# Expert rows gathered from token order through slot lists worked out on PE, in place of row scatters

## The chip, the cores and the metric

The kernel runs on one core of one Trainium2 chip. Its time is the device time of one execution in microseconds (us). The core has five engines that run beside each other and hand work over by semaphores: PE (matmuls and transposes), DVE (vector work), ACT (activations, copies with a scale), POOL (GpSimd) and SP, which here only issues DMAs. Indirect DMAs, whose row numbers come from a list in SBUF, are issued by POOL.

## The reference

Eight images of 256 tokens with 256 channels go through one block: a modulated layer norm, linear attention with decay, a residual, a second modulated layer norm, and a mixture of 64 experts with a shared expert. The part that the change touches, cut down:

```python
x = x + ga * attention(layernorm(x) * (1 + ca) + sa)
h = layernorm(x) * (1 + cb) + sb                 # (8, 256, 256)
x = x + gb * ffn(h)
# ffn: E, K, H, F = 64, 6, 256, 96; CAP = 48
t = h.reshape(-1, H)
topk_w, topk_ids = grouped_topk(t @ gate_w, bias)  # 6 of 64 experts, from 4 of 8 groups
order = argsort(topk_ids.reshape(-1))
pos = place of each (token, choice) within its expert; valid = pos < CAP
buf = zeros((E, CAP + 1, H)).at[expert, slot].set(t[tok])[:, :CAP]
out = (silu(buf @ w_gate) * (buf @ w_up)) @ w_down        # per expert
y = segment_sum(out[expert, pos] * valid * weight, tok)
ffn = y + silu(t @ ws_gate) * (t @ ws_up) @ ws_down
```

The 48 places of an expert are for the whole run, in the order of the tokens: the first images fill most of them.

## The kernel before, in words

Each engine has a program of its own, written out by hand in straight line, with a wait in front of each step that needs another engine. Three stages follow each other.

The **token steps** s = 0 to 9 are pipelined over images: step s does the attention of image s (`norm1_*`, `mask`, `values`, the projection), the second norm, router logits and the shared expert's first half of image s−1 (`norm2_rows`, `norm2_transpose`, `gate_up`), and the router's positions and slots and the shared expert's output of image s−2 (`positions`, `slots`, `shared_out`). In the last steps the parts that have no image left fall away.

- DVE computes the choice of experts (g_sum, g_pick, e_val, sel), then the weights, then with `slots` the row in a table of 4096 slots (64 per expert; `slot_ix`) of each of a token's six choices. A choice that got no place points outside the table.
- POOL computes powers (`power`: reciprocal roots of variances), the second norm's scale and shift (`norm2_rows`, which makes h2s and then h2row, the row that PE transposes), and with `dispatch` the row scatters: for each image 12 indirect DMAs (2 tiles, 6 choices), each of 128 rows of 336 floats. A row holds the 256 channels, the 64 weights of the token and the slot keys. They write `rows_dram`, which SP has filled with zeros at the start (`st_zero`), so that empty slots read as zero. The scatters of image s−3 are spread over POOL's step s.
- SP loads weights and the second norm's tables (`load_mod` into mod_b, one image ahead), in the order of its program.

The **pair stage** handles the 64 experts as 32 pairs (128 slots each), pipelined over q. SP reads the rows of two pairs at a time from `rows_dram` once all scatters have landed. PE transposes the rows of pair q+1, does gate and up of pair q, transposes the hidden tile of pair q−1 and does down for q−2. ACT scales each result by its slot's weight (`wcols`, copied out of the row by DVE). DVE finds out from the keys in the row which (token, choice) the slot belongs to (`larger`, `rank`, `y_rows`); POOL (`put`) settles with a small addition (`settle`) and scatters the 128 result rows to `y_dram`, which has been filled with zeros. Four result buffers (`OBUF`) go round; `e_free` says that one is free.

The **y stage** reads the six result rows of each token back from `y_dram`, sums them and adds them to what `shared_out` left.

Of the kernel before, what the change touches and what calls it, by code (L numbers as in the profile page):

```python
# [27 lines left out]
TKEY = KEYS + 8  # L28
ROWW = 336
# [34 lines left out]
def adaln_attention_moe(nc, x, qkv_w, qkv_norm_w, proj_w, proj_norm_w, norm_w, s, gate_w, bias,  # L64
                        w_gate, w_up, w_down, ws_gate, ws_up, ws_down, c, wmod, out):
    with ExitStack() as ctx:
# [3 lines left out]
        def sem(name):  # L70
# [3 lines left out]
        rows_dram = nc.dram_tensor("rows_dram", [ROWS, ROWW], F32, kind="Internal").ap()  # L74
# [13 lines left out]
        slot_key = sb("slot_key", [P, PAIRS])  # L88
        token_key = sb("token_key", [P, B * NT])
# [35 lines left out]
        hT = sb("hT", [P, KC, N])  # L125
        hsq = sb("hsq", [P, KC, N])
# [22 lines left out]
        h2s = sb("h2s", [P, NT, C])  # L149
        h2row = [sb(f"h2row{i}", [P, NT, ROWW]) for i in range(HBUF)]  # L150
# [13 lines left out]
        e_rep = sb("e_rep", [P, NT, E])  # L164
# [8 lines left out]
        key = sb("key", [P, NT, E])  # L173
        slot_ix = [sb(f"slot_ix{i}", [P, NT, 8], U32) for i in range(HBUF)]
        s_exp = sb("s_exp", [F, N])
        s_gu = sb("s_gu", [F, N])
        s_h = sb("s_h", [F, N])
        sh_g = sb("sh_g", [P, NT, C])

# [20 lines left out]
        e_h = [h2s[:, i, 0:F] for i in range(NBUF)]  # L200
        e_ht = [s_h[:, 0:P], s_h[:, P:N]]
        e_out = ([oT[:, i].rearrange("p j t -> p (j t)") for i in range(NT)]
                 + [osq[:, i].rearrange("p j t -> p (j t)") for i in range(OBUF - NT)])
# [25 lines left out]
        ld_projw ld_shared ld_modb0 ld_modb1 ld_gb e_free st_fill ld_y0 ld_y1  # L229
        ld_y2 ld_y3 st_mod st_zero st_rows0 st_rows1 st_rows2 st_put0 st_put1  # L230
# [42 lines left out]
        def _(sp):  # L273
# [82 lines left out]
        def _(pool):  # L356
# [126 lines left out]
            for s in range(B):  # L483
                step(s)
# [870 lines left out]
```

## Time and profile before

| | us |
|---|---|
| median of 3 runs | 442.98 |
| lowest, highest | 439.25, 451.26 |
| the profiled execution | 442.4 |
| its span in the profile | 440.7 |
| busy: PE | 300.1 (68%) |
| busy: DVE | 265.2 (60%) |
| busy: POOL | 185.8 (42%) |
| busy: ACT | 93.9 (21%) |

All durations below are from the one profiled execution, whose time is that of the table; starts are counted from the beginning of its span, so 1.7 us of the execution lie outside. No engine is busy all the time. The token steps reach to the last scatter at 313.74, the pair stage from 318.96 to about 395, the y stage to the end. In the rows that follow, "out<-in" are the tiles written and read, L is a line of the kernel before, and a bracket at the end of a row says how long the engine stood idle before and what ended that.

### The profile page before, as it was taken

How to read it: one execution, taken by the hardware profiler on the slowest of the kernel's cores; microseconds unless marked ns; L12 is line 12 of the kernel's file. 1: busy time of each engine (PE TensorE's matmuls, PEld its weight loads, DVE VectorE, ACT ScalarE, POOL GpSimd, SP SyncE). 2: the span in 40 equal slices, each digit the busy share in tenths (PEclk: the TensorE clock that was granted, in tenths of full speed). 3: DMA queues.
4: the chain of work that ended last, by engine and by line, in shares of the span. 5: the costliest groups of instructions: out<-in, count | busy, mean ns of one | idle time of the engine just before them, and what ended most of it. 6: DMA issues, size and time to landing. Idle time of an engine off the chain costs nothing.

```text
span 440.7 us, 6937 instructions
## 1 busy us (share of the span) xinstructions
PE 300.1 (68%) x2382; PEld 223.2 (51%) x2382; DVE 265.2 (60%) x1069; ACT 93.9 (21%) x245; POOL 185.8 (42%) x247
## 2 busy tenths in 40 slices
PE   3595968959729759869689581500099999843854
PEld 3463856848618648758568460300055555412643
DVE  3557073786576777759756868421077675723674
ACT  5230413304204204113133010000034333430000
POOL 5110111132644665566555646777425554650000
PEclk9698695998978977968959995655589999975999
DMA  6922999999924114014014000000289997119992
GB/s 187 333 91 71 284 385 285 282 291 223 364 80 161 65 52 142 22 38 151 6 39 147 5 4 4 5 3 2 71 286 280 265 281 186 40 44 396 414 415 100
DMA packets 63337, 71.62 MB, mean 163 GB/s; under 512 B 7893, under 2 KB 58721, under 8 KB 63302
## 3 DMA queue, kind: packets, MB, share of 16 engines
q1 hardware_dynamic: 41782, 51.05, 39.2%
q10 hardware_dynamic: 15376, 15.47, 10.1%
q0 software_dynamic: 6144, 4.66, 3.6%
q8 instruction: 19, 0.31, 0.3%
q14 instruction: 16, 0.13, 0.1%
HBM read 46.29 MB, written 40.93 MB: 198 GB/s over the span
## 4 chain that ended last, share of the span: by engine, by line
PE 34%; issue 16%; POOL 15%; DVE 15%; DMA 14%; ACT 3%; another core or an unknown queue 2%; SPq 1%; POOLq 0%; ACTq 0%; DVEq 0%
POOL rows_dram L426 8%; DMA y_dram<-oT,y_rows 7%; DMA egu<-y_dram 4%; PE ps_o L1198 4%; PE ps_a L1102 3%; DVE scm L815 3%; PE ps_c L1225 3%; PE ps_b L1216 2%; PE ps_s L1304 2%; POOL h2s L436 2%; POOL h2row L440 2%; PE ps_o L1194 2%; PE ps_a L1206 2%; PE ps_b L1111 2%
## 5 line engine op out<-in xcount | busy, mean ns | idle before, releaser
L426 POOL DMA_INDIRECT rows_dram<-h2row,slot_ix x96 | 95.2, 991 | 45.9 <-issue 18.1
L410 POOL TENSOR_TENSOR rstd<-ve,half_exp 128x2 f32<-128x2 f32 x15 | 11.2, 750 | 90.7 <-DVE ve L648 90.7
L815 DVE TENSOR_TENSOR scm<-ps_s,decay 128x2048 f32<-128x2048 f32 x16 | 36.6, 2286 | 16.7 <-PE ps_s L1177 11.4
L1206 PE MATMUL ps_a<-ident,h2row 128*128 128x128 f32 x32 | 8.5, 417 | 40.7 <-POOL h2row L440 40.7
L1304 PE MATMUL ps_s<-egu,x 128*64 128x192 f32 x256 | 29.4, 351 | 0.1
L1198 PE MATMUL ps_o<-scm,v_eo 128*32 128x128 f32 x512 | 25.7, 346 | 4.0 <-DVE scm L815 3.9
L523 ACT ACTIVATE h2T<-ps_a 128x512 f32<-128x512 f32 x8 | 4.8, 597 | 104.0 <-PE ps_a L1206 104.0
L1015 DVE TENSOR_TENSOR egu<-egu 128x1536 f32<-128x1536 f32 x8 | 14.1, 1756 | 21.0 <-DMA egu<-y_dram 21.0
L1206 PEld LDWEIGHTS ps_a<-ident,h2row 128*128 128x128 f32 x32 | 5.3, 203 | 41.7 <-POOL h2row L440 41.7
L1330 PE MATMUL ps_a<-egu,ident 128*128 128x256 f32 x48 | 14.0, 452 | 17.8 <-DVE egu L1015 17.8
L1293 PE MATMUL ps_a<-ident,h2row 128*128 128x128 f32 x12 | 3.4, 372 | 28.4 <-DMA h2row<-rows_dram 28.4
L1225 PE MATMUL ps_c<-h2T,ws_gu 128*96 128x256 f32 x64 | 21.8, 504 | 0.0
L821 DVE TENSOR_SCALAR r_den<-r_exp 128x128 f32<-128x128 f32 x8 | 1.8, 226 | 32.8 <-ACT r_exp L586 32.8
L1330 PEld LDWEIGHTS ps_a<-egu,ident 128*128 128x128 f32 x48 | 10.5, 225 | 21.1 <-issue 13.8
L1102 PE MATMUL ps_a<-hT,w_qkv 128*128 128x256 f32 x64 | 19.0, 448 | 3.0 <-ACT hT L546 3.0
L1198 PEld LDWEIGHTS ps_o<-scm,v_eo 128*32 128x32 f32 x512 | 16.2, 134 | 9.3 <-issue 8.4
L1160 PE MATMUL ps_c<-w_proj,oT 128*128 128x256 f32 x64 | 15.8, 389 | 7.2 <-ACT v_eo L523 5.8
L414 POOL TENSOR_TENSOR pool_pad<-half_exp 128x1 f32<-128x1 f32 x40 | 8.0, 200 | 28.9 <-ACT oT L523 23.8
L1304 PEld LDWEIGHTS ps_s<-egu,x 128*64 128x64 f32 x256 | 16.7, 141 | 5.8 <-DVE x L980 0.9
L605 ACT ACTIVATE z<-ps_s 128x96 f32<-128x96 f32 x32 | 7.9, 247 | 54.9 <-PE ps_s L1304 54.2
L504 POOL DMA_INDIRECT y_dram<-oT,y_rows x16 | 15.9, 994 | 8.3 <-issue 5.0
L980 DVE COPY x<-ps_a 128x256 f32<-128x256 f32 x16 | 6.7, 419 | 20.7 <-PE ps_a L1293 20.7
(225 smaller groups left out, 747.0 us busy)
## 6 DMA issues: line engine op xcount, KB each, us to landing
y_dram<-y_zeros ACTq DMA_DIRECT2D x8, 1536.0 KB
egu<-y_dram SPq DMA_DIRECT2D x16, 768.0 KB, 10.0
egu<-in_L_ffn_w_gate SPq DMA_DIRECT2D x16, 384.0 KB
egu<-in_L_ffn_w_up SPq DMA_DIRECT2D x16, 384.0 KB
ed<-in_L_ffn_w_down SPq DMA_DIRECT2D x16, 384.0 KB
rows_dram<-y_zeros SPq DMA_DIRECT2D x1, 5376.0 KB, 28.1
mod_b<-mod_dram SPq DMA_DIRECT2D x8, 384.0 KB
pre<-in_L_attn_x SPq DMA_DIRECT2D x8, 256.0 KB, 6.4
```

What stands on the lines that cost most here:

```text
L410: g.tensor_tensor(out_, in_, half_exp[:, which], ALU.pow).then_inc(S[done], 1)
L426: g.indirect_dma_start(out=rows_dram, out_offset=bass.IndirectOffsetOnAxis(ap=slot_ix[b % HBUF][:, tile, j:j + 1], axis=0), in_=h2row[b % ...
L504: g.indirect_dma_start(out=y_dram, out_offset=bass.IndirectOffsetOnAxis(ap=y_row[w][:, 0:1], axis=0), in_=e_out[n], in_offset=None, bounds ...
L815: v.tensor_tensor(scm[:].rearrange("p r j q t -> p (r j q t)"), ps_s[:].rearrange("p r n -> p (r n)"), decay[:].rearrange("p r j q t -> p ...
L1015: v.tensor_tensor(y[:, :, 0:3], y[:, :, 0:3], y[:, :, 3:6], ALU.add).then_inc(S["y_half"], 1)
L1102: last = mm.matmul(ps_a[:, N * j:N * j + N], w_qkv[:, k, P * j:P * j + P], hT[:, k], start=(k == 0), stop=(k == KC - 1))
L1160: last = mm.matmul(ps_c[:, C * i:C * i + C], oT[:, i, k], w_proj[:, k], start=(k == 0), stop=(k == KC - 1))
L1198: last = mm.matmul(dst[32 * r:32 * r + 32], vq, scm[:, r, j, q], start=(q == 0 and not tile), stop=(q == 1), skip_group_check=True)
L1206: last = mm.transpose(ps_a[:, N * j + T * i:N * j + T * i + T], h2row[b % HBUF][:, i, P * j:P * j + P], ident[:])
L1225: last = mm.matmul(ps_c[0:F, N * g_:N * g_ + N], ws_gu[:, k, g_], h2T[:, k], start=(k == 0), stop=(k == KC - 1))
L1304: last = mm.matmul(e_gups[n][rows].rearrange("p (g f) -> p g f", f=F), xt[n][:, k, rows], egu[:, slot // 2, :, 2 * (slot % 2) + half, k], ...
L1330: last = mm.matmul(ysum[b % 2][:, C * i:C * i + C], ident[:], y[:, i, j], start=(j == 0), stop=(j == 2))
```

## The change

The rows of the slots are no longer scattered by token. Each image's h2row tile (256 channels and 64 weights, 320 floats a row) is stored by SP in token order to `h2_dram`, which has one more row of zeros for empty slots. Which token stands in which slot is worked out in SBUF: slot numbers are split into 128 places (low bits) and 32 pairs (high bits). DVE makes for each of the 12 choices of an image a mask over the 32 pairs, times the token's row and times a key of its tile and choice (`hot`, bf16). ACT makes for each choice a ramp over the 128 places, relu(place + 1 − low) (`ramps`, in the memory of hT and hsq). PE multiplies ramps by masks and sums over tokens and choices (`invert`), DVE adds this up over images (`add_picks`). At the end one matmul with a table of second differences (`unramp`) turns the ramps into single places, and DVE (`indices`) makes the lists of tokens (`tok_ix`) and of result rows (`y_ix`) from it. POOL then gathers the rows of each pair with one indirect DMA (`get`), 14 of them ahead, and issues gathers and result scatters by turns. Result buffers are 14 instead of 4, and the row scatters, their zero fill, the keys in the rows and DVE's part in the pair stage that read them go. h2s is written in place over z2. Some semaphores are merged; where they are waited for is the same.

```diff
--- before.py
+++ after.py
...
-            sp.dma_start(rows_dram.rearrange("(p r) c -> p (r c)", p=P).rearrange("p (a n) -> p a n", n=C),
-                         spread(y_zeros[:], 1, ROWS * ROWW // P // C)).then_inc(S["st_zero"], 16)
             sp.wait_ge(S["q_tp"], 2)
+            sp.wait_ge(S["c_const"], 10)
+            sp.dma_start(h2_dram[B * N:HROWS].rearrange("o (a n) -> (o a) n", n=E), y_zeros[0:KEYS // E, 0:E]
+                         ).then_inc(S["st_none"], 16)
...
+            def store_h2(b):
+                sp.wait_ge(S["w_ready"], b + 1)
+                sp.dma_start(h2_v[b], h2row[b % HBUF][:]).then_inc(S[f"st_h{b % HBUF}"], 16)
+
             for b in range(2, B):
                 sp.wait_ge(S["h2_ready"], b - 1)
                 load_mod(b)
-
-            for i in range(HBUF):
-                sp.wait_ge(S[f"st_rows{i}"], 16 * ((B - 1 - i) // HBUF + 1) * NT * TOPK)
-            def load_rows(d, buf):
-                sp.dma_start(row_bufs[buf], rows_v[d]).then_inc(S[f"ld_xr{buf}"], 16)
...
+                store_h2(b - 2)
+            store_h2(B - 2)
+            store_h2(B - 1)
...
@@ gpsimd
-            def dispatch(b, lo, hi):
...
+            for i in range(HBUF):
+                pool.wait_ge(S[f"st_h{i}"], 16 * ((B - 1 - i) // HBUF + 1))
+            pool.wait_ge(S["st_none"], 16)
+            pool.wait_ge(S["ix_ready"], 1)
+            settle(0)
+
+            def get(q):
+                seen(pool, S["xtp"], q + 1 - XBUF)
+                seen(pool, S["wcol_ready"], q + 1 - XBUF)
+                g.indirect_dma_start(out=xr[q % XBUF], out_offset=None, in_=h2_dram,
+                                     in_offset=bass.IndirectOffsetOnAxis(ap=tok_ix[:, q:q + 1], axis=0),
+                                     bounds_check=last_row, oob_is_err=False).then_inc(S[f"ld_xr{q % XBUF}"], 16)
+
+            def put(q):
+                pool.wait_ge(S["ix_ready"], 2)
+                pool.wait_ge(S["e_evac"], q + 1)
+                g.indirect_dma_start(out=y_dram, out_offset=bass.IndirectOffsetOnAxis(ap=y_ix[:, q:q + 1], axis=0),
+                                     in_=e_out[q % OBUF], in_offset=None, bounds_check=last_y,
+                                     oob_is_err=False).then_inc(S[f"st_put{q % OBUF // 2}"], 16)
+
+            for q in range(AHEAD):
+                get(q)
             pool.wait_ge(S["st_fill"], 16 * B)
...
             for q in range(PAIRS):
-                put(q, q % OBUF, q % WBUF, 16 * ((q + 1) // OBUF) if q >= OBUF - 1 else None)
+                put(q)
+                if AHEAD + q < PAIRS:
+                    get(AHEAD + q)
...
@@ scalar
+            def ramps(b):
+
+                act.wait_ge(S["slots_ready"], b + 1)
+                seen(act, S["v_done"], min(b + 4, B))
+                seen(act, S["inv_done"], b)
+                for n in range(NT * TOPK):
+                    last = a.activation(ramp[:, n], neg_t[:], ACT.Relu, scale=-1.0, bias=lo_up[:, n:n + 1])
+                last.then_inc(S["ramp_ready"], 1)
...
+                if s >= 3:
+                    ramps(s - 3)
                 if has_prev:
                     act.wait_ge(S["h2t_done"], s)
...
@@ vector, slots(b)
                 for i in range(NT):
-                    last = v.max(h2row[b % HBUF][:, i, KEYS:TKEY], key[:, i])
+                    last = v.max(key_top[:, i], key[:, i])
...
+                v.tensor_scalar(slot_u[:], key_top[:, :, 0:TOPK], -1.0, float(ROWS), ALU.mult,
+                                ALU.add).then_inc(S["slot_step"], 1)
+                v.tensor_scalar(lo_u[:], slot_u[:], P - 1, None, ALU.bitwise_and).then_inc(S["slot_step"], 1)
+                v.tensor_scalar(hi_u[:], slot_u[:], 7, None, ALU.logical_shift_right).then_inc(S["slot_step"], 1)
...
+                v.tensor_scalar(lo_up[:], lo_u[:].rearrange("p i j -> p (i j)"), -1.0, 1.0, ALU.mult,
                                 ALU.add).then_inc(S["slots_ready"], 1)
+                v.tensor_scalar(hi_neg[:], hi_u[:].rearrange("p i j -> p (i j)"), -1.0, None,
+                                ALU.mult).then_inc(S["slot_step"], 1)
...
+                v.tensor_tensor(hot[:, :, 0], spread(neg_t[:, 0:PAIRS], 1, NT * TOPK), spread(hi_neg[:], 2, PAIRS),
+                                ALU.is_equal).then_inc(S["slot_step"], 1)
+                v.tensor_tensor(hot[:, :, 1], hot[:, :, 0], spread(pick_key[:, b], 2, PAIRS), ALU.mult
+                                ).then_inc(S["hot_ready"], 1)
+                v.tensor_scalar(hot[:, :, 0], hot[:, :, 0], row_ix[:, 0:1], None, ALU.mult).then_inc(S["hot_ready"], 1)
...
@@ tensor
+            def invert(b):
+
+                seen(pe, S["attn_ready"], min(b + 3, B))
+                seen(pe, S["picks_added"], b)
+                pe.wait_ge(S["ramp_ready"], b + 1)
+                pe.wait_ge(S["hot_ready"], 2 * b + 2)
+                for n in range(NT * TOPK):
+                    last = mm.matmul(ps_c[:, P:P + 2 * PAIRS], ramp[:, n], hot[:, n].rearrange("p a q -> p (a q)"),
+                                    start=(n == 0), stop=(n == NT * TOPK - 1))
+                last.then_inc(S["inv_done"], 1)
...
+                if s >= 3:
+                    invert(s - 3)
                 if has_prev:
                     norm2_transpose(s - 1)
```

On POOL, from the last image's second norm to the first result scatter, the order was (h2row and slot_ix have three buffers, pool_pad is the tile of the settling add):

```order
L440 TENSOR_TENSOR h2row1<-h2s,mod_b1 128x2x256
L426 DMA rows_dram<-h2row2,slot_ix2 4096x336 x8
L414 TENSOR_TENSOR pool_pad<-half_exp 128x1
L426 DMA rows_dram<-h2row0,slot_ix0 4096x336 x12
L414 TENSOR_TENSOR pool_pad<-half_exp 128x1
L426 DMA rows_dram<-h2row1,slot_ix1 4096x336 x12
L414 TENSOR_TENSOR pool_pad<-half_exp 128x1
L504 DMA y_dram<-oT,y_rows 12288x256
```

On the same engine, from the same place, it is now (scm, decay and the h2row buffers hold the gathered rows):

```order
L427 TENSOR_TENSOR h2row1<-z2,mod_b1 128x2x256
L417 TENSOR_TENSOR pool_pad<-half_exp 128x1
L471 DMA scm<-h2_dram,tok_ix 128x320 x6
L471 DMA decay<-h2_dram,tok_ix 128x320 x6
L471 DMA h2row0<-h2_dram,tok_ix 128x320 x2
L478 DMA y_dram<-oT,y_ix 12288x256
L471 DMA h2row1<-h2_dram,tok_ix 128x320
```

The 32 row scatters between the second norm and the pair stage are gone, and 14 gathers of 128 rows stand there, followed by result scatters and gathers by turns without an add between them.

On DVE, from the last image's slot list to the first expert pair, the order was:

```order
L922 TENSOR_TENSOR key<-keep,row_key 128x128 [waits slot_step]
L635 MEMSET pad 128x1 [waits slot_step]
L926 MAX h2row<-key 128x8 x2
L929 COPY h2row<-token_key 128x2 [waits slot_step]
L930 TENSOR_SCALAR slot_ix<-h2row 128x16
L908 TENSOR_TENSOR sh_g<-ps_b,gb_all 128x512 [waits ld_gb,dn_done]
L911 TENSOR_TENSOR pre<-sh_g,x_1 128x512 [waits sh_gated]
```

On DVE it is now, from the same maxima to the sum over images:

```order
L913 MAX key_top<-keep 128x8 x2
L916 TENSOR_SCALAR slot_u<-key_top 128x12 [waits slot_step]
L919 TENSOR_SCALAR lo_u<-slot_u 128x12 [waits slot_step]
L920 TENSOR_SCALAR hi_u<-slot_u 128x12
L923 TENSOR_SCALAR lo_up<-lo_u 128x12 [waits ramp_ready,slot_step]
L926 TENSOR_SCALAR hi_neg<-hi_u 128x12 [waits slot_step]
L930 TENSOR_TENSOR hot<-neg_t,hi_neg 128x12x32 [waits inv_done,slot_step]
L933 TENSOR_TENSOR hot<-hot,pick_key 128x12x32 [waits slot_step]
L936 TENSOR_SCALAR hot<-hot,row_ix 128x12x32 [waits hot_ready]
L895 TENSOR_TENSOR sh_g<-ps_b,gb_all 128x512 [waits ld_gb,dn_done]
L898 TENSOR_TENSOR pre<-sh_g,x_1 128x512 [waits sh_gated]
L945 TENSOR_TENSOR picks<-picks,ps_c 128x64 [waits picks_added,inv_done]
```

Between the slot numbers and sh_g eight operations stand where two stood, and behind `pre` comes a wait for PE's inversion.

## Rows read from the trace of the kernel before

**Rows 1.** The chain that ended last: start us, us, what.
```profile
313.74 1.97 DMA rows_dram<-h2row,slot_ix
...
315.90 2.61 DMA h2row<-rows_dram
...
392.86 2.38 DMA y_dram<-osq,y_rows
```
**Rows 2.** Busy times by stretch: us, engines with counts, PE's clock, DMA share, GB/s.
```profile
277.59:281.46 3.87, 2.63 (x8) 1.52 (x6) 3.39 (x22) 0.48 (x2) 2.95 (x4) 0.76 0.05 11
281.46:298.05 16.59, 1.50 (x8) 0.92 (x8) 5.36 (x41) 0.00 (x0) 12.97 (x14) 0.54 0.03 3
299.50:318.90 19.40, 0.00 (x0) 0.00 (x0) 0.00 (x0) 0.00 (x0) 11.70 (x13) 0.50 0.13 34
```
**Rows 3.** The line of the row scatters: duration ns min/median/max.
```profile
L426 POOL DMA_INDIRECT rows_dram<-h2row,slot_ix x96: 966/973/1212, 108.6 to 313.7; - x96
```
**Rows 4.** The timeline of PE in the pair stage: start us, us, instructions.
```profile
330.04 0.51 PE L1293 MATMUL ps_a<-ident,scm 128*128 128x128 f32 x2
...
332.12 0.50 PE L1293 MATMUL ps_b<-ident,scm 128*128 128x128 f32 x2
```
**Rows 5.** Step 3's residual, SP's first weight load, and the page's row of the fill.
```profile
123.86 0.88 DVE L800 SCALAR_TENSOR_TENSOR x<-ps_c,fac,mod_b 128x256 f32<-128x256 f32 x2 [4.10 <-DMA mod_b<-mod_dram]
...
42.31 21.95 SPq L312 DMA_DIRECT2D egu<-in_L_ffn_w_gate  x1
...
rows_dram<-y_zeros SPq DMA_DIRECT2D x1, 5376.0 KB, 28.1
```
**Rows 6.** The timeline of DVE and POOL around the second norm of step 5.
```profile
187.62 0.74 DVE L654 TENSOR_SCALAR z<-x,mv,rstd 128x256 f32<-128x256 f32 x2 [0.36 <-POOL rstd L410]
...
188.78 1.28 POOL L436 TENSOR_TENSOR h2s<-z,mod_b 128x512 f32<-128x512 f32 x1
```
**Rows 7.** DVE's choice and slot list, in step 5 and for the last image.
```profile
190.48 0.28 DVE L917 SCALAR_TENSOR_TENSOR keep<-ps_c,sel 128x128 f32<-128x128 f32 x1
...
203.41 0.18 DVE L837 TENSOR_TENSOR g_sum<-g_top 128x16 f32<-128x16 f32 x1
...
208.05 0.42 DVE L891 TENSOR_SCALAR h2row<-w_raw,w_rec 128x64 f32<-128x64 f32 x2
...
281.46 0.17 DVE L837 TENSOR_TENSOR g_sum<-g_top 128x16 f32<-128x16 f32 x1
...
285.12 0.17 DVE L853 TENSOR_SCALAR g_pick<-g_rep 128x16 f32<-128x16 f32 x1 [2.31 <-remote]
...
298.05 0.68 DVE L908 TENSOR_TENSOR sh_g<-ps_b,gb_all 128x512 f32<-128x512 f32 x1
```
**Rows 8.** The timeline of step 5 around PE's transposes of the second norm.
```profile
191.47 1.12 PE L1206 MATMUL ps_a<-ident,h2row 128*128 128x128 f32 x4 [4.42 <-POOL h2row L440]
192.24 0.68 DVE L908 TENSOR_TENSOR sh_g<-ps_b,gb_all 128x512 f32<-128x512 f32 x1
192.62 0.60 ACT L523 ACTIVATE h2T<-ps_a 128x512 f32<-128x512 f32 x1 [12.23 <-PE ps_a L1206]
195.69 1.97 PE L1216 MATMUL ps_b<-gate_sb,h2T 128*128 128x64 f32 x8
198.01 0.23 DVE L821 TENSOR_SCALAR r_den<-r_exp 128x128 f32<-128x128 f32 x1 [4.36 <-ACT r_exp L586]
```
**Rows 9.** ACT's decay table at the start, 16 activations of one size.
```profile
6.70 4.78 ACT L532 ACTIVATE decay<-neg_gap,s_row 128x128 f32<-128x128 f32 x16
```
**Rows 10.** POOL's indirect DMAs back to back, and result scatters beside DVE's column copies.
```profile
312.46 0.97 POOL L426 DMA_INDIRECT rows_dram<-h2row,slot_ix  x1 [0.30 <-issue]
...
368.43 0.99 POOL L504 DMA_INDIRECT y_dram<-osq,y_rows  x1 [0.16 <-issue]
...
369.67 0.30 DVE L997 COPY wcols<-h2row 64x1 f32<-64x1 f32 x2
369.81 0.99 POOL L504 DMA_INDIRECT y_dram<-osq,y_rows  x1 [0.16 <-issue]
```

More of the change, by code:

```diff
@@ L148, in adaln_attention_moe @@
         z2 = sb("z2", [P, NT, C])
-        h2s = sb("h2s", [P, NT, C])
-        h2row = [sb(f"h2row{i}", [P, NT, ROWW]) for i in range(HBUF)]
+        h2row = [sb(f"h2row{i}", [P, NT, KEYS]) for i in range(HBUF)]
         h2T = sb("h2T", [P, KC, N])
@@ L163, in adaln_attention_moe @@
         e_best = sb("e_best", [P, NT, 8])
-        e_rep = sb("e_rep", [P, NT, E])
+        e_rep = r_den
         sel = sb("sel", [P, NT, E])
@@ L172, in adaln_attention_moe @@
         row_key = sb("row_key", [P, NT, E])
-        key = sb("key", [P, NT, E])
-        slot_ix = [sb(f"slot_ix{i}", [P, NT, 8], U32) for i in range(HBUF)]
+        key = keep
+        key_top = sb("key_top", [P, NT, 8])
+        slot_u = sb("slot_u", [P, NT, TOPK], U32)
+        lo_u = sb("lo_u", [P, NT, TOPK], U32)
+        hi_u = sb("hi_u", [P, NT, TOPK], U32)
+        lo_up = sb("lo_up", [P, NT * TOPK])
+        hi_neg = sb("hi_neg", [P, NT * TOPK])
+        picks = sb("picks", [P, 2 * PAIRS])
+        pick_u = sb("pick_u", [P, PAIRS], U32)
+        pick_t = sb("pick_t", [P, PAIRS], U32)
+        pick_j = sb("pick_j", [P, PAIRS], U32)
+        tile_f = sb("tile_f", [P, PAIRS])
+        j_f = sb("j_f", [P, PAIRS])
+        tok_f = sb("tok_f", [P, PAIRS])
+        tok_ix = sb("tok_ix", [P, PAIRS], U32)
+        y_ix = sb("y_ix", [P, PAIRS], U32)
         s_exp = sb("s_exp", [F, N])
-        s_gu = sb("s_gu", [F, N])
+        s_gu = s_exp
         s_h = sb("s_h", [F, N])
         sh_g = sb("sh_g", [P, NT, C])
+        hot = sb("hot", [P, NT * TOPK, 2, PAIRS], BF16)
+        unramp = neg_gap
         egu = sb("egu", [P, QUADS, 2, 4, KC, F])
@@ L199, in adaln_attention_moe @@
         e_gu = [z2[:, i, 0:F] for i in range(NBUF)]
-        e_h = [h2s[:, i, 0:F] for i in range(NBUF)]
+        e_h = [sh_g[:, i, 0:F] for i in range(NBUF)]
         e_ht = [s_h[:, 0:P], s_h[:, P:N]]
         e_out = ([oT[:, i].rearrange("p j t -> p (j t)") for i in range(NT)]
-                 + [osq[:, i].rearrange("p j t -> p (j t)") for i in range(OBUF - NT)])
+                 + [osq[:, i].rearrange("p j t -> p (j t)") for i in range(NT)]
+                 + [k_eo[i][:, j] for i in range(2) for j in range(KC)]
+                 + [h_both[:, i, j] for i in range(2) for j in range(KC)] + [qT[:, j] for j in range(KC)])
         flat = egu[:].rearrange("p a g e k f -> p (a g e k f)")
@@ L441, in norm2_rows, with unramp_table @@
+                g.tensor_tensor(h2row[b % HBUF][:, :, 0:C], z2[:], spread(mod_b[b % 2][:, 1], 1, NT),
                                 ALU.add).then_inc(S["h2_ready"], 1)
+            def unramp_table():
+                g.memset(unramp[:], 0.0).then_inc(S["c_const"], 1)
+                for i, f in enumerate((1.0, -2.0, 1.0)):
+                    pool.wait_ge(S["c_const"], 11 + i)
+                    g.affine_select(out=unramp[:], in_=unramp[:], pattern=[[1, P]], compare_op=ALU.not_equal, fill=f,
+                                    base=-i, channel_multiplier=-1).then_inc(S["c_const"], 1)
@@ L1280, in _ @@
             token_steps(step, B + 1)
+            invert(B - 1)
+            pe.wait_ge(S["picks_added"], B)
+            pe.wait_ge(S["c_const"], 14)
+            pe.wait_ge(S["f1"], B)
+            mm.matmul(ps_o[:, 0:2 * PAIRS], unramp[:], picks[:], start=True, stop=True).then_inc(S["unramped"], 1)
             pe.wait_ge(S["pre_ready"], B)
```

295 lines of the change are left out of this document (127 added, 168 removed).

## The prediction

> **What bounds the kernel now.** I read the chain that ended last first, since only work on it can shorten the run. It says that the tail of the token steps is POOL's: the last row scatter starts at 313.74 us and lands 1.97 us later, SP starts to read the rows back at 315.90, the last scatter of results leaves at 392.86 and lands 2.38 later [rows 1]. The busy times of the stretches show the same: from 299.50 to 318.90 PE, DVE and ACT do nothing at all, while POOL issues the last image's scatters (13 entries, one of them its small settling add); just ahead of that, from 281.46 to 298.05, DVE works 5.36 of 16.59 us and POOL 12.97 [rows 2]. The view of the scatter's line counts 96 of them, median 973 ns, dearest 1212 [rows 3]. So about 20 us of the span are a queue of scatters with idle engines around it. Before that stretch each token step is bound by the hand-overs between DVE, PE and POOL. Behind it, the expert pairs go at PE's pace: two transposes of following pairs start at 330.04 and 332.12, 2.08 us apart [rows 4]. The stage of the y sums (from 395.24, where the last result has landed [rows 1], to the end of the 440.7 us span) the change doesn't touch.
>
> The sum is made against the profiled execution: 442.4 us, of which 440.7 are span and 1.7 lie around it. The median of the three runs shown is 442.98, so the two agree within 0.6 us, though the runs spread from 439.25 to 451.26. About 2% (8.8 us) is what a measurement of this kernel can tell from no change.
>
> **The change part by part.**
>
> *1. The zero fill of the slot rows goes.* SP wrote 5376 KB, 28.1 us to landing, and the weight loads queued behind it: the first of them sat 21.95 us in SP's queue. SP then issues the loads of the second norm's tables late, and in step 3 DVE's residual waits 4.10 us on such a table [rows 5]. Without the fill the queue moves on about as much earlier as it was held, far more than 4.10, so the wait goes: −4.1 us. What is late next in that step is the ordinary chain over PE and DVE, which the other steps show. SP also gains a 320 KB store of the new rows per image, behind a DVE signal that comes early in the step; the table load of the image after next stands ahead of it, so nothing urgent is queued behind.
>
> *2. Twelve scatters per image leave POOL's token steps.* One of them stands between POOL's power for the second norm and its product h2s. In step 5 DVE's z ends at 187.62 + 0.74 = 188.36 and h2s begins at 188.78 [rows 6]: 0.42 late, of which I take 0.35 as the scatter's. h2row is what PE waits for, so this is on the path, in steps 3 to 7: −1.75. The other scatters stand where POOL has time. Steps together: −5.85. The extreme the other way is that none of it shows (0), since another chain may be 0.4 us behind.
>
> *3. New work inside the steps.* DVE gets five small operations (0.17 to 0.2 each by its own small ones, [rows 7]), three on 384 elements (0.3 to 0.55 each, scaled from 0.68 for 512 [rows 8]) and one addition, and loses one copy: some 2.1 us net. They stand around sh_g, which ends at 192.92; PE's next user of a DVE result in that step, the logits, starts at 195.69, and DVE itself then idles 4.36 us before r_den [rows 8]. So 2.8 us of cover for what must pass before PE's step, and none of the 2.1 shows; without it the 2.1 would lie on the path of five steps, +10. ACT makes twelve ramps of 128x128: sixteen ACTIVATEs of that size took 4.78, 0.30 each, so 3.6 us [rows 9], in a 12.23 us wait for PE's transposes [rows 8]. PE does twelve bf16 matmuls of 64 columns. Eight f32 ones of 64 columns took 1.97 in a row, 0.25 each [rows 8]; at that rate twelve are 3.0, and I take 0.8 as an estimate for bf16, near a quarter of it. Either fits into PE's wait of 4.42 us for h2row [rows 8]. In step 8 there is no next attention and less cover: +0.45, my estimate of one DVE operation of 384 elements.
>
> *4. The hand-over.* This is the large term. In before, the last image's g_sum starts at 281.46 and the slot list is done only at 298.05, when sh_g starts: 16.6 us. The same code in step 5 takes 208.47 − 203.41 = 5.06 for the choice and 192.24 − 190.48 = 1.76 for the slot list, 6.8 in all. The 9.8 us between are idle DVE, in pieces such as 2.31 before g_pick, put down to "remote", a releaser the profile can't name [rows 7, 8]. All the while POOL scatters back to back [rows 2]. I take it that without scatters DVE goes at its pace of step 5, and give the other case a rival. Then, in the time of the old trace: 281.46 + 5.06 = 286.5; the sum of the image before +0.3, 286.8; the slot list 1.76, 288.6; two small operations, 289.0; twelve ramps 3.6, 292.6 (DVE's three on 384 elements, sh_g and its sum, about 3 us, lie beside them); inversion 0.8, 293.4; one addition and the matmul that undoes the ramps 0.7, 294.1 (0.2 and 0.25 by rows of their size, the rest for two hand-overs); five dependent small DVE operations 1.1, 295.2; POOL's settling add and the hand-over to it 0.6, 295.8 (between two result scatters the add opens 0.39 [rows 10]); with step 8's 0.45 it is 296.2. The first gather takes the place of the first row load at 315.90 [rows 1]: −19.7.
>
> *5. The pair stage changes its bound.* POOL issues 32 gathers and 32 result scatters, 64 indirect DMAs in one queue: 14 gathers, then one scatter and one gather by turns, then 14 scatters. No gather is in the trace, the nearest rows are the scatters: back to back from 312.46 to 313.74, 1.28 apart [rows 1, 10]; result scatters with an add between them from 368.43 to 369.81, 1.38 apart [rows 10]. At 1.28 the last starts 63 × 1.28 = 80.6 after the first and lands 2.4 later: 83.0 against 395.24 − 315.90 = 79.3 before, +3.7. At 1.38 it is +10.0 (63 × 0.10 = 6.3 more). Below a pitch of about 1.22 PE's chain ends last again, at +0 or a little under. I take 1.28, since all 64 are back to back without an add. DVE's shorter pair work (three of its eight operations go) was not what PE waited for, and is counted at nothing; ACT writes a result buffer only when the scatter of 14 pairs before has landed, which by the pitches is earlier (for the last pair 48 × 1.28 + 2.4 = 63.8 us after the first gather, against 2.4 + 31 × 2.08 = 66.9 at the earliest).
>
> Here a rule speaks against the change. The trace shows result scatters of 0.99 each while DVE makes its copies of the weight columns [rows 10], which is the price of undisturbed ones to 0.02. The Trainium skill, page "SBUF — State Buffer", section "Who interferes with whom", says that DVE in a two-port mode and GpSimd share one pair of ports as an exclusive lock, so that the one that comes second stands still. By that rule the issue of the 64 DMAs would be stretched wherever DVE holds the lock, and the sum would be rival C's and not this one; the rows on the copies don't bear it out.
>
> **Sum:** −5.85 − 19.7 + 3.7 = −21.85; 442.4 − 21.85 = 420.5 us.
>
> **The rivals.**
>
> *A: as forecast,* 413 to 429: the pitch of 1.38 costs 6.3 more, the steps gain up to 5.85 less (either, or half of both: 424 to 427, at most 429 with a dearer hand-over), or it goes better than the sum (PE's bound in the pairs, −3.7, and 2 to 4 of the hand-over's estimates). Chance 0.62.
>
> *B: the DVE gaps of the last image stay.* For it: in the profile nothing names the scatters as releaser; in the 3.87 us ahead of that stretch POOL scattered too, and DVE was busy for 3.39 of them [rows 2]; in step 5 scatters lie beside the choice as well. Against it: nowhere else in the trace are DVE's small operations that far apart, and only there is POOL's queue never empty. Then 9.8 us come back: 430.3 (and a little more, for the new small operations). Chance 0.23.
>
> *C: an indirect DMA costs more than the median.* Gathers may cost more than scatters, since they read rows all over DRAM and write SBUF, or DVE's copies hold POOL off: all 64 at the dearest scatter, 1.212 instead of 0.973 [rows 3], add 64 × 0.24 = 15.3: 435.8, no change that can be told. Chance 0.09.
>
> *D, the slower side: POOL's endless indirect DMAs hold the other engines up,* as in the tail, if the gaps there were their doing and come with each: 9.8 us beside 13 scatters is 0.75 per DMA. For the pair stage: PE waits for DVE twice in each pair, and 64 × 0.75 = 48 us on 79.3 give 127 instead of 83.0, so 465. It decides from 0.40 per DMA (64 × 0.40 = 25.6, the gain of items 1, 2 and 4), and is slower by 2% from 0.54 (8.8 more). Against it: before, pairs keep 2.08 us beside groups of result scatters 1.38 apart. Chance 0.06. That the change doesn't do what it says (gathers ahead of PE, no scatters in the steps) I leave out: the order of POOL's instructions shows it.
>
> **How the numbers follow.** Likeliest A, 420.5. The range takes in A and B: 413 to 433. Outside it lie C and D, 0.15. Faster by over 2% (under 434) are A and B nearly whole, 0.83; within 2%: C and a bit of B, 0.11; slower 0.06.
>
> **What would show it.** A first gather near 290 us of the span (296.2 − 5.85); 64 indirect DMAs about 1.28 apart with PE idling between later pairs; about 84 us from the first gather to the first y load; no wait on the table in step 3; DVE gaps of over 1 us absent in the last image; ramps and inversion inside waits of ACT and PE. I am wrong if the last image's choice still takes over 10 us (B), if the pitch is over 1.5 (C), or if the transposes of the pairs come over 2.6 us apart (D). A first gather later than 300 would say that the chain over ACT, PE and DVE, which the trace of before doesn't have, was priced too low.

## The result and the profile after

The changed kernel takes 440.61 us (median of 10 runs, 432.59 to 444.83), the kernel before 443.29 in the same measurement. The ratio is 0.982, 95% interval 0.976 to 0.989. Executions of a kernel mostly fall into a shorter and a longer group, so each ratio in this document compares the shorter ones of both kernels (the medians alone would give 0.994), and the traces of e2 and e9 are of longer ones. So the changed kernel is faster, but by about 1.8% and not by the 5% forecast (420.5), and its time lies outside the range of 413 to 433. The profiled execution took 436.0 us with a span of 434.2.

The first part of the run went better than forecast, the pair stage much worse. Ahead of the pairs: the timeline of DVE for the last image (g_sum and the weights, as in [rows 7]) and POOL's first gathers and last result scatter, and its landing from the chain.

```profile
268.43 0.17 DVE L824 TENSOR_TENSOR g_sum<-g_top 128x16 f32<-128x16 f32 x1
...
272.57 0.42 DVE L878 TENSOR_SCALAR h2row<-w_raw,w_rec 128x64 f32<-128x64 f32 x2
...
281.92 0.18 DVE L960 CAST tok_ix<-tok_f 128x32 uint32<-128x32 f32 x1
...
283.06 1.30 POOL L471 DMA_INDIRECT scm<-h_dram,tok_ix  x1 [0.60 <-issue]
284.67 1.00 POOL L471 DMA_INDIRECT scm<-h_dram,tok_ix  x1 [0.31 <-issue]
285.97 1.00 POOL L471 DMA_INDIRECT scm<-h_dram,tok_ix  x1 [0.30 <-issue]
...
386.45 0.98 POOL L478 DMA_INDIRECT y_dram<-osq,y_ix  x1 [0.30 <-issue]
```

```profile
386.45 2.36 DMA y_dram<-osq,y_ix
```

The last g_sum starts 13.0 us earlier than in [rows 7], the weights follow it after 4.14 us (start to start, 9.57 before), and the first gather comes 14.63 after g_sum, at 283.06. But the pair stage lasts from there to 386.45 + 2.36 = 388.81, which is 105.75 us instead of 79.3 before and 83.0 forecast. The busy times of its stretches (columns as in [rows 2]: the stretch, PE, PE's weight loads, DVE, ACT, POOL, PE's granted clock, DMA share, GB/s) show that PE was busy all through 340 to 350 and got less done:

```profile
290.00:300.00 10.00, 6.37 (x41) 3.27 (x37) 2.99 (x14) 1.18 (x5) 7.85 (x8) 0.84 0.58 124
300.00:310.00 10.00, 8.22 (x35) 3.40 (x34) 3.41 (x15) 2.65 (x9) 5.39 (x6) 0.50 0.64 190
...
340.00:350.00 10.00, 10.00 (x45) 4.21 (x41) 3.88 (x19) 3.17 (x10) 6.12 (x6) 0.50 0.96 237
...
370.00:380.00 10.00, 10.00 (x75) 5.57 (x74) 5.69 (x25) 4.81 (x15) 4.85 (x5) 1.00 0.10 35
```

PE's granted clock was at the lower level (0.50, 1.2 GHz) for most of 300 to 360, with 45 PE instructions in ten microseconds against 75 at the higher level. In the timeline of the first pairs something else comes ahead of that:

```profile
292.97 0.88 PE L1353 MATMUL ps_s<-egu,x 128*64 128x192 f32 x8
...
296.43 0.88 PE L1353 MATMUL ps_s<-egu,x 128*64 128x192 f32 x8 [0.42 <-DVE x L1018]
...
298.81 0.25 ACT L593 ACTIVATE z<-ps_s 128x96 f32<-128x96 f32 x1 [4.02 <-PE ps_s L1353]
...
299.70 0.45 PE L1360 MATMUL ps_s<-ident,sh_g 128*96 128x128 f32 x1 [2.39 <-issue]
300.08 1.12 PE L1366 MATMUL ps_o<-ed,s_h 96*64 96x256 f32 x4
...
301.13 0.70 PE L1342 MATMUL ps_b<-ident,scm 128*128 128x128 f32 x2
...
303.09 0.47 ACT L498 ACTIVATE oT<-ps_c,wcols 128x256 f32<-128x256 f32 x1 [3.86 <-remote]
303.13 0.42 DVE L1018 COPY x<-ps_a 128x256 f32<-128x256 f32 x1 [3.27 <-PE ps_b L1342]
303.31 0.37 SPq L324 DMA_DIRECT2D egu<-in_L_ffn_w_gate  x1
```

ACT's function at 298.81 is that of the third pair, whose matmuls had ended at 293.85; ACT had been idle for 4.02 us. At 303.1 ACT, DVE and SP go on within 0.25 us of each other, ACT after 3.86 us and DVE after 3.27 us of standing idle; the PE work that they waited for had ended by 301.83 at the latest. I call this **lateness**: from the timeline, the start of ACT's first function of a pair minus the end of that pair's last gate and up matmul. Undisturbed it is 0.04 to 0.07 us. It counts whatever keeps ACT from that function, also a wait of the ACT instruction ahead of it.

### The profile page after: what moved, and what is told of

It is laid out like the page before. It is cut to its first block, busy times and chain, and to the rows that moved or that the text cites. A ratio compares the mean times of both kernels' runs of the same rounds, so it can differ in the third digit from the quotient of the medians.

```text
span 434.2 us, 7124 instructions
## 1 busy us (share of the span) xinstructions
PE 321.2 (74%) x2480; PEld 229.5 (53%) x2480; DVE 266.3 (61%) x1037; ACT 123.4 (28%) x341; POOL 116.3 (27%) x145
## 4 chain that ended last, share of the span: by engine, by line
PE 40%; issue 26%; DVE 14%; POOL 9%; DMA 7%; ACT 3%; SPq 1%; POOLq 0%; another core or an unknown queue 0%; DVEq 0%
PE ps_s L1353 8%; DMA egu<-y_dram 5%; PE ps_o L1228 4%; PE ps_c L1366 3%; PE ps_o L1366 3%; PE ps_c L1256 3%; PE ps_a L1132 3%; PE ps_b L1342 2%; PE ps_o L1224 2%; PE ps_s L1360 2%; POOL rstd L413 2%; POOL h2row L427 2%; POOL z L423 2%; PE ps_b L1246 2%; PE ps_a L1342 2%
## 5 line engine op out<-in xcount | busy, mean ns | idle before, releaser
L1353 PE MATMUL ps_s<-egu,x 128*64 128x192 f32 x256 | 38.4, 434 | 2.7 <-DVE x L1018 2.7
L1236 PE MATMUL ps_a<-ident,h2row 128*128 128x128 f32 x32 | 7.7, 385 | 35.6 <-POOL h2row L427 35.6
L534 ACT ACTIVATE h_both<-neg_t,lo_up 128x128 bf16<-128x128 f32 x96 | 28.9, 401 | 4.2 <-DVE lo_up L923 4.2
L1023 DVE SCALAR_TENSOR_TENSOR z<-z,ps_s 128x96 f32<-128x96 f32 x32 | 8.1, 254 | 34.8 <-issue 25.3
L1353 PEld LDWEIGHTS ps_s<-egu,x 128*64 128x64 f32 x256 | 20.5, 174 | 12.7 <-issue 5.0
L1132 PE MATMUL ps_a<-h_both,w_qkv 128*128 128x256 f32 x64 | 19.3, 455 | 3.0 <-ACT h_both L522 3.0
L1379 PEld LDWEIGHTS ps_a<-egu,ident 128*128 128x128 f32 x48 | 10.5, 225 | 18.0 <-issue 13.3
L1256 PE MATMUL ps_c<-h2T,ws_gu 128*96 128x256 f32 x64 | 19.6, 462 | 0.0
L1207 PE MATMUL ps_s<-qT,k_eo 32*128 32x128 f32 x512 | 18.8, 283 | 0.0
L1207 PEld LDWEIGHTS ps_s<-qT,k_eo 32*128 32x128 f32 x512 | 15.7, 186 | 4.2 <-issue 4.2
L1190 PEld LDWEIGHTS ps_c<-w_proj,oT 128*128 128x128 f32 x64 | 11.5, 189 | 10.4 <-issue 7.8
```

What stands on the lines that cost most here:

```text
L534: last = a.activation(ramp[:, n], neg_t[:], ACT.Relu, scale=-1.0, bias=lo_up[:, n:n + 1])
L1132: last = mm.matmul(ps_a[:, N * j:N * j + N], w_qkv[:, k, P * j:P * j + P], hT[:, k], start=(k == 0), stop=(k == KC - 1))
L1190: last = mm.matmul(ps_c[:, C * i:C * i + C], oT[:, i, k], w_proj[:, k], start=(k == 0), stop=(k == KC - 1))
L1207: last = mm.matmul(ps_s[:, r, col:col + T], k_eo[q][32 * r:32 * r + 32, j, ts], qT[32 * r:32 * r + 32, j, ts], start=True, stop=True)
L1256: last = mm.matmul(ps_c[0:F, N * g_:N * g_ + N], ws_gu[:, k, g_], h2T[:, k], start=(k == 0), stop=(k == KC - 1))
L1353: last = mm.matmul(e_gups[n][rows].rearrange("p (g f) -> p g f", f=F), xt[n][:, k, rows], egu[:, slot // 2, :, 2 * (slot % 2) + half, k], ...
```

## The experiments

Theory 1: indirect DMAs that POOL issues close together hold up instructions that wait on ACT, DVE and SP; the low clock follows. Its rivals, theories 2 and 3, are described in the expectation of e1. The table has lateness over the 32 pairs (sum: of those above 0.15, less 0.06 each), and the ratio to the kernel before.

| kernel | POOL's DMAs in the pairs, pitch us | stage us | largest lateness | over 1 us | sum | ratio |
|---|---|---|---|---|---|---|
| before | 32, 1.38 in groups | 79.3 | 2.58 | 7 | 16.6 | 1 |
| changed | 64, 1.30 | 105.8 | 6.15 | 7 | 23.0 | 0.982 |
| e1 plain loads | 32, 2.07 | 74.8 | 0.07 | 0 | 0 | 0.918 |
| e2 first 18 | 50, 1.30 then 2.07 to 3.55 | 106.0 | 12.88 | 4 | 22.4 | 0.962 |
| e3 hold PE | 64, 1.31 | 112.7 | 4.03 | 6 | 13.0 | 1.001 |
| e4 two under way | 64, mean 1.98 | 127.0 | 0.07 | 0 | 0 | 1.040 |
| e5 fill put back | 64, 1.30 | 109.4 | 9.83 | 8 | 27.2 | 0.990 |
| e6 before, no row scatters | 32, 1.39 in groups | 77.0 | 1.60 | 3 | 6.0 | 0.919 |
| e7 64 bytes | 64, 1.30 | 109.4 | 6.54 | 5 | 19.6 | 0.996 |
| e8 extra scatters | 64, 1.28 | 106.8 | 13.22 | 10 | 39.6 | 0.999 |
| e9 one add | 64, 1.41 | 109.1 | 7.22 | 8 | 31.8 | 0.986 |
| e10 four adds | 64, 2.21 | 142.1 | 0.07 | 0 | 0 | 1.078 |
| e11 8 ahead | 64, 1.41 | 106.8 | 4.48 | 8 | 21.7 | 0.984 |
| e12 more PE work | 64, 1.32 | 105.7 | 7.22 | 10 | 35.7 | 0.989 |

The row of the kernel before can't be compared with the others. Most of its starts that are over 1 us late, the largest among them, follow an ACT copy that had to wait for one of the four result buffers (L510 is where POOL, having seen a result scatter land, tells that one is free):

```profile
371.53 0.88 PE L1304 MATMUL ps_s<-egu,x 128*64 128x192 f32 x8
...
374.61 0.47 ACT L523 ACTIVATE oT<-ps_o,wcols 128x256 f32<-128x256 f32 x1 [2.92 <-POOLq L510]
...
374.99 0.24 ACT L605 ACTIVATE z<-ps_s 128x96 f32<-128x96 f32 x1
```

e6 has the same four buffers; all other kernels of the table have 14.

**e1, plain row loads.**

```diff
+            for q in range(XBUF):
+                plain(q)      # SP: xr[q % XBUF] <- 128 consecutive rows of h2_dram
...
-            for q in range(AHEAD):
-                get(q)
```

> The changed kernel, but the 32 gathers are issued by SP as plain loads of 128 consecutive rows each, of the same size (so each pair gets other tokens' rows than its own); POOL has the 32 result scatters alone. Theory 1 (POOL's indirect DMAs, when they stand close together, hold up waiting instructions on ACT, DVE and SP, PE gets gaps, and its clock falls to the lower level): the pair stage goes from 105.7 us to 78 to 84, pairs 2.07 apart, no second fall of the clock; 436.0 of the profiled run becomes 410 to 416. Theory 2 (trickle: PE starts on the first landed gather, its own gaps lower the clock, POOL has no part in it): 18 plain loads come quickly too, so 410 to 416 as well. Theory 3 (the traffic of the rows crowds out the weight loads): same bytes, so 430 or more.

405.25 us, ratio 0.918 (0.912 to 0.925). The same number of bytes by SP, from consecutive rows, and the stage is 74.8 us; from the fourth pair on, pairs go 2.07 apart at a clock of 1.00, as in this stretch:

```profile
314.00:334.00 20.00, 20.00 (x148) 11.09 (x148) 10.75 (x48) 9.34 (x30) 9.10 (x10) 1.00 1.08 271
```

Theory 3 falls. The 32 gathers alone take back some 28 us (0.982 less 0.918, of 443) of what the change gains.

**e2, the first 18 gathers only.**

```diff
+            for q in range(XBUF):
+                get(q)
...
                 put(q)
-                if AHEAD + q < PAIRS:
-                    get(AHEAD + q)
```

> The changed kernel with the first 18 gathers only, all ahead of the result scatters; the later 14 are left out, so pairs 18 to 31 work on the rows of pairs 0 to 13. Theory 1: held-up instructions only in the first 24 us, then result scatters at PE's pace, clock high to the end; pair stage 83 to 90, total 413 to 421. Theory 2: the start is the same, the clock falls and stays low as in the changed kernel; 428 or more. Theory 3: 14 of 32 row transfers less, a gain of less than half of 22 us: 425 to 431.

Ratio 0.962 (0.952 to 0.971), some 426 us: less gain than theory 1 said. Its six runs lie between 423.9 and 442.3 us, and the trace, with its stage of 106.0, is of one of 436.2. There, lateness ends with the fifth pair, at 310, but pairs then go 3.55 apart at the low clock until about 347. So theory 1 was wrong in one part: the clock doesn't come back when the held-up instructions end.

**e3, PE waits for 14 gathers.**

```diff
             pe.wait_ge(S["slots_ready"], B)
+            for q in range(AHEAD):
+                pe.wait_ge(S[f"ld_xr{q}"], 16)
```

> The changed kernel, but PE begins the first pair only when all first 14 gathers have landed (about 20 us later). Theory 2: no trickle, PE goes on without gaps, clock at the higher level some 5 us after its start and to the end, pairs 2.07 apart or at POOL's 2.6: pair stage 21 + 73 to 84 = 94 to 105, total 425 to 436. Theory 1: gathers and result scatters by turns still stand 1.3 apart, so gaps of over 1 us on ACT and DVE and a fall of the clock come all the same: pair stage 108 to 120, total 438 to 450.

444.18 us, ratio 1.001 (0.997 to 1.006). The first five pairs have next to no lateness (at most 0.11 us); then, with gathers and result scatters by turns, it comes (4.03 in the seventh pair). Theory 2, the trickle at the start, falls.

**e4, two under way.**

```diff
+            def fly(issue, q, name, count):
+                if len(flying) >= 2 and flying[-2][1]:
+                    pool.wait_ge(S[flying[-2][0]], flying[-2][1])
+                issue(q)
+                flying.append((name, count))
```

> The changed kernel, but POOL issues an indirect DMA only when the one before the last has landed (of result scatters every second one waits so), which spreads them. Theory 1: ACT and DVE start within 0.3 us of what they wait for, PE's clock doesn't fall for gaps of theirs; POOL's pitch is now 1.7 to 2.0 and ends the stage, 64 of them: 108 to 125 us, total 438 to 455, but with pairs limited by rows, not by held-up instructions. Theory 2: the same gaps as in the changed kernel at the same places, and longer.

458.28 us, ratio 1.040 (1.031 to 1.049), a little above what was expected, and not one late start in 32 pairs, though single DMAs still stand 1.3 apart.

**e5, the zero fill put back.**

```diff
+            sp.dma_start(void_dram.rearrange("(p r) c -> p (r c)", p=P).rearrange("p (a n) -> p a n", n=C),
+                         spread(y_zeros[:], 1, ROWS * 336 // P // C)).then_inc(S["st_void"], 16)
```

> The changed kernel with a fill of 5376 KB put back at the old place in SP's queue (zeros into a table that nothing reads). If the fill alone makes the wait on the second norm's table in step 3, the wait of about 4 us comes back and the run takes 4 us longer (440 profiled, 444.6 by the median of 440.6); if the scatters had a part in it, the wait stays away and the time within 1 us.

434.19 us, ratio 0.990 (0.982 to 0.998), whose interval overlaps that of the changed kernel. What decides is in the trace. SP issues the load of the table at 106.14, nearly as late as in the kernel before (109.97) and far behind the changed kernel (90.53), and the residual of step 3, which waited 4.10 us in [rows 5], doesn't wait (the row of DVE has no bracket):

```profile
41.59 20.85 SPq L323 DMA_DIRECT2D h_dram<-y_zeros  x1
...
106.14 1.19 SPq L313 DMA_DIRECT2D mod_b<-mod_dram  x1
...
117.28 0.86 DVE L791 SCALAR_TENSOR_TENSOR x<-ps_c,fac,mod_b 128x256 f32<-128x256 f32 x2
```

**e6, the kernel before without its row scatters.**

```diff
-                for n in range(lo, hi):
+                for n in range(0):
```

> The kernel before without its 96 row scatters (the zero fill stays, so all pairs work on zeros and the weights of the slots are zero); SP loads the rows as soon as the last slot list is there. Theory 1 (indirect DMAs close together hold up waiting instructions): the last image's choice runs without gaps of over 0.5 us, 5.1 us from g_sum to the weights, and each of the steps 3 to 7 is 1.5 to 2.5 us shorter than in the kernel before; row loads start near 280 us, and the whole takes 405 to 410. Rival (the gaps are DVE's own, the steps' gain came from elsewhere): the 9.8 us of gaps stay, steps 0.35 shorter, 418 to 424.

401.87 us, ratio 0.919 (0.911 to 0.926). It still has the fill, and no wait in step 3 either. The gaps of the last image are gone:

```profile
268.79 0.18 DVE L837 TENSOR_TENSOR g_sum<-g_top 128x16 f32<-128x16 f32 x1
...
272.94 0.42 DVE L891 TENSOR_SCALAR h2row<-w_raw,w_rec 128x64 f32<-128x64 f32 x2
...
274.65 0.68 DVE L908 TENSOR_TENSOR sh_g<-ps_b,gb_all 128x512 f32<-128x512 f32 x1
```

From the first image's g_sum to the eighth's it takes 189.1 us (79.69 to 268.79), with the scatters 201.1 (80.33 to 281.46), in the changed kernel 188.0 (80.44 to 268.43). So the 96 scatters, with the waits for them, cost the kernel before 36 us (0.919 of 439), of which 12 are in the token steps.

**e7, 64 bytes a row.**

```diff
-                g.indirect_dma_start(out=xr[q % XBUF], out_offset=None, in_=h2_dram,
+                g.indirect_dma_start(out=xr[q % XBUF][:, 0:16], out_offset=None, in_=few_dram,
```

> The changed kernel, its 32 gathers at the same places, but of 64 bytes per row instead of 1280 (so the pairs work on what lay in the buffers but for 16 columns). Theory 1a (the issue on POOL holds the others up): the same gaps of several us on ACT and DVE while gathers stand 1.3 us apart, the clock falls, within 1% of the changed kernel, 436 to 443. Theory 1b (the rows under way do): no gap over 1 us, clock high, the stage ends by POOL's 64 times 1.3 us = 83 us, 411 to 418.

438.93 us, ratio 0.996 (0.990 to 1.002): a twentieth of the bytes, and no gain. So the number of bytes under way is not the cause (1b falls).

**e8, extra scatters beside plain loads.**

```diff
+                g.indirect_dma_start(out=void_dram[q], out_offset=bass.IndirectOffsetOnAxis(ap=tok_ix[:, q:q + 1], axis=0),
+                                     in_=y_zeros[:], in_offset=None,
+                                     bounds_check=last_row, oob_is_err=False).then_inc(S["st_void"], 16)
```

> The kernel with plain row loads on SP (405 us), with 32 extra scatters of 128 rows of 1024 bytes into tables that nothing reads, at the places where the changed kernel has its gathers. Theory 1a: scatters from POOL's queue hold the others up just as gathers do; gaps of several us, the clock falls, pair stage 98 to 106, 425 to 435. Theory 1c (only gathers do, since they write SBUF): pairs 2.07 apart, the stage ends by POOL, 83 us, 410 to 414.

437.91 us, ratio 0.999 (0.995 to 1.003): nobody needs these 32 DMAs, and by the two ratios (0.999 less 0.918, of 440) they cost some 36 us on top of e1, a little more than expected. Its timeline has the clearest case:

```profile
291.37 0.88 PE L1367 MATMUL ps_s<-egu,x 128*64 128x192 f32 x8
291.90 0.97 POOL L485 DMA_INDIRECT void_dram<-y_zeros,tok_ix  x1 [0.30 <-issue]
...
295.59 0.25 ACT L607 ACTIVATE z<-ps_s 128x96 f32<-128x96 f32 x1 [6.15 <-remote]
...
299.86 0.47 ACT L512 ACTIVATE oT<-ps_c,wcols 128x256 f32<-128x256 f32 x1 [3.86 <-remote]
301.12 0.97 POOL L492 DMA_INDIRECT y_dram<-oT,y_ix  x1 [0.57 <-issue]
...
305.47 0.25 ACT L607 ACTIVATE z<-ps_s 128x96 f32<-128x96 f32 x1 [5.14 <-PE ps_s L1367]
```

The matmuls of the fourth pair end at 291.37 + 0.88 = 292.25, and ACT's function of that pair starts at 305.47. POOL meanwhile goes on with one DMA every 1.28 us until 299.57, and with two more at 301.12 and 302.39; then it has to wait for ACT itself.

**e9, e10, e11, pauses on POOL.** One or four settling adds ahead of each indirect DMA, and in e11 one add with 8 gathers ahead instead of 14.

```diff
+            def pause():
+                for i in range(4):      # 1 in e9 and e11
+                    if paused[0]:
+                        pool.wait_ge(S["paused"], paused[0])
+                    settle(2).then_inc(S["paused"], 1)
+                    paused[0] += 1
...
-AHEAD = 14
+AHEAD = 8      # e11 only
```

> The changed kernel with one settling addition on POOL ahead of each indirect DMA, as the result scatters of the kernel before had. Pitch 1.38 to 1.45 us instead of 1.30. Theory 1a with a short pause being enough (result scatters 1.38 apart in groups held nobody up by much over 1 us): gaps of ACT and DVE under 1.5 us, clock high, POOL's 64 DMAs end the stage, 64 times 1.4 and 2.4 = 92 us instead of 105.7: 421 to 426 in the profiled run. Theory 1a with the share of time that POOL issues being what counts: about as the changed kernel, 434 to 442.

434.75 us, ratio 0.986 (0.978 to 0.994). A pitch of 1.41 is no cure: lateness up to 7.22.

> The changed kernel with four settling additions, each waiting for the one before, ahead of each indirect DMA: pitch 2.2 to 2.8 us. Both forms of theory 1a: no gap over 1 us, and every pair waits for POOL only: 64 times the pitch. At 2.4 that is 154 us instead of 105.7 and 484 in all; what is told by it is whether the clock and the gaps behave at that pitch. If gaps of over 2 us stay at this pitch, theory 1a falls.

474.36 us, ratio 1.078 (1.073 to 1.083). At 2.21 us lateness is gone, but POOL's queue of 64 is the stage (63 times 2.21 is 139 of the 142.1). The clock falls all the same (0.50 from 340 to 400); here pairs wait for rows. ACT starts on time beside a gather, 0.05 us after the matmuls' end:

```profile
301.61 0.88 PE L1364 MATMUL ps_s<-egu,x 128*64 128x192 f32 x8
301.85 1.02 POOL L481 DMA_INDIRECT decay<-h_dram,tok_ix  x1
302.54 0.25 ACT L604 ACTIVATE z<-ps_s 128x96 f32<-128x96 f32 x1 [1.16 <-PE ps_s L1364]
```

> As with one settling addition, and 8 gathers ahead instead of 14, so that fewer stand in a row at the start and gathers and result scatters by turns begin earlier. If the row of gathers at the start does most of the harm: 6 to 10 us less than with 14 ahead, 415 to 428. If each DMA does the same harm wherever it stands: within 3 us of it.

433.09 us, ratio 0.984 (0.979 to 0.989), equal to e9 within the intervals: the row of gathers at the start is no worse than the turns behind it.

**e12, more PE work.**

```diff
+                    for i in range(4 if 2 <= q < 24 else 0):
+                        mm.matmul((ps_a, ps_b)[n][:, C:2 * C], upper[:], hot[:, 0:4].rearrange("p n a q -> p (n a q)"),
+                                  start=True, stop=True)
```

> The changed kernel, with four extra bf16 matmuls of 256 columns (on data of no use, into a free half of a bank) ahead of the transposes of pairs 3 to 24. They cost PE about 0.43 us a pair at the higher clock and 0.86 at the lower. If the low clock (some 50 us of the pair stage) is what costs most and PE's extra work keeps or brings it back: the low stretches shrink to under 20 us, pairs go at POOL's 2.65 us, and the run is 10 to 16 us shorter than the changed kernel (420 to 426 profiled). If the held-up instructions set the pace and the clock only follows: the held-up waits of up to 6 us stay, the low stretches stay, and with 3 to 9 us more of PE work the run is as long as the changed kernel or up to 9 us longer (436 to 445).

433.9 us, ratio 0.989 (0.984 to 0.993), which overlaps that of the changed kernel. Taken over the seven stretches of 10 us from 290 to 360, the granted clock says 26 us at the lower level, in the changed kernel 53; two of them:

```profile
310.00:320.00 10.00, 9.90 (x80) 5.96 (x79) 4.01 (x18) 3.19 (x12) 6.22 (x7) 1.00 0.97 280
...
340.00:350.00 10.00, 6.81 (x55) 4.18 (x53) 2.67 (x13) 1.77 (x6) 7.15 (x7) 0.98 1.02 284
```

The stage is as long as that of the changed kernel (105.7), with more lateness (35.7 against 23.0). How the excess divides between lateness and clock this run doesn't tell: the extra matmuls take at least 9 us of PE (22 pairs at 0.43), and 27 us less at the lower level give back some 11 (2.07 instead of 3.55 a pair), so the two may cancel. What comes first is plain from the traces. In the changed kernel the clock rose at 292.4 and fell at 299.2, and the first late start (matmuls' end 292.56, ACT 293.79) lies between; in e8 it fell at 295.4, with ACT overdue since 290.17. So here the clock is a consequence, and a cost where it lasts (e2), but not the first cause. None of the versions that make all 32 gathers beats the changed kernel beyond the intervals.

## Why the prediction was wrong, point by point

In the prediction's own terms: the steps gave −13.0 us where it had −5.85, the hand-over −19.8 where it had −19.7, and the pair stage +26.4 where it had +3.7. Together that is −6.4 (442.4 to 436.0) instead of −21.85.

- *The zero fill.* The wait in step 3 went, but the fill alone didn't make it: with the fill and without row scatters (e5, e6) it stays away too. The fill used up the slack. In e5 the table lands at 116.60 for a residual at 117.28, in e6 at 119.29 for 119.42, 10.5 to 10.6 us after its issue; in the kernel before the wait ended 13.9 us after it (109.97 to 123.86), beside the first scatters, which start at 108.6 [rows 3]. So the scatters were needed for the wait; that SP or its DMA was held up like ACT is argued, and no run has the scatters without the fill.
- *The scatters in the steps.* The place was right and the size wrong: I took 0.35 us a step for the one scatter on POOL's path and 4.1 for the fill, −5.85 in all. It was −13.1 (201.1 to 188.0). e6, which leaves out the scatters and the waits for them, has −12.0, so the scatters cost the steps far more than POOL's own time; through which waits was not followed. The trace had shown gaps with "remote" as their releaser, and I used them only for the last image.
- *New work hidden.* Right by the totals: with all of it the steps take 188.0 us, in e6 without it 189.1.
- *The hand-over.* Right: 14.63 us from g_sum to the first gather, 14.74 forecast. The gaps of the last image went with the scatters, as e6 shows without the rest of the change, so rival B falls.
- *The pair stage.* Here the prediction failed: it let POOL's queue end the stage and put what the queue does to the other engines at nothing. The pitch was right, 1.30 measured for 1.28, and at that pitch 64 DMAs alone would take 63 × 1.30 + 2.4 = 84.3 us. But the stage took 105.75. It is rival D, which I gave 0.06: POOL's DMAs hold the others up. Its price by the stage is (105.75 − 79.3) / 64 = 0.41 us for each DMA, beside my 0.75 from the tail and the 0.40 from which I said that it decides; only the larger gain in the steps keeps the sum below the kernel before. I argued against it that pairs keep 2.08 us beside groups of result scatters. But those were groups of two to four with waits between them, 32 in 79.3 us, and I took them for a row of 64: in e6, with result scatters in such groups, the stage still takes 77.0.
- *The rule on ports.* The prediction set it beside rival C, a stretched issue on POOL. The pitch of 1.30 shows none of that. The Trainium skill, page "SBUF — State Buffer", section "Who interferes with whom", says that DVE and GpSimd share a locked pair of ports, and that PE and ACT never wait on anyone. The trace of e8 doesn't agree as far as starting on time goes: ACT, which has no part in that lock, starts up to 13.22 us late, while POOL's DMAs go on at 1.28. So a lock that holds POOL or DVE doesn't by itself explain it.

What stays open is the way in which the issue holds the others up. It is not the number of bytes (e7), it is scatters as well as gathers (e8), and it needs DMAs close together (e4, e10). The trace adds one thing: ACT itself doesn't hesitate. In the semaphore records of the changed kernel (some are missing from a trace) PE's signal for the third pair stands at 298.79, 4.94 us after the matmuls' end and 2.4 us after PE began the next pair's, and ACT starts 0.02 us later. So in this record it is the signal that comes late. The longest waits of the changed kernel, e2 and e8 end 2.1 to 2.3 us after POOL's row of DMAs breaks off (in the changed kernel at 301.29, ACT at 303.46), but those of e9 and e12 end while POOL still issues. Which shared part of the chip the signals wait for no run here tells.

## What to carry to other kernels

Count POOL's indirect DMAs as work on every engine that waits on semaphores beside them, not only on POOL: here 32 more of them in the row cost 28 to 36 us (changed kernel and e8 against e1), of which POOL's own queue explains some 9 (84.3 against a stage of 74.8). Keep them apart by 2 us or let only two be under way, if their number leaves time for that (here it didn't: e4 and e10 are slower than the kernel before), and give SP every transfer that needs no list. When an idle gap's releaser can't be named, ask what else the chip was doing in all gaps of that kind before pricing one of them.

## What the runs showed of the hardware that was not expected

- Instructions of ACT started up to 13.22 us after the end of the work that they waited for (e8), beside indirect DMAs issued every 1.28 us; at 2.07 (e1) and 2.21 us (e10), and with two under way at a mean of 1.98 (e4), no more than 0.07.
- A gather of 64 bytes per row costs POOL as much as one of 1280: a pitch of 1.30 in both (e7).
- PE's clock stayed at the lower level for 36 us (e2, 311 to 347; in e11 for 25 us, 353 to 378) while PE was busy all the time and nothing was late; pairs went 3.55 us apart instead of 2.07. In the kernel before it rose 5 us after the pairs began.
